# GroupNorm, attention and projection of 16 images: the last projection chunk's sum and store move into the next image, and ScalarE's queue issues the reads of moved tiles

## The diff under test

The sum of the last projection chunk moves from VectorE's step 63 to step 0 of the image after, and its store from the end of SyncE's list for an image to step 1 of the next; the waits for both stores at an image's end go, and a load of the residual waits for its buffer's earlier store from the first use on. TensorE's wait for a free ps_f bank now also holds for an image's first filler (fill_free is no longer cleared at its start). In steps with i % 4 == 2 the sum of a projection chunk stands ahead of the transpose. The two reads of moved tiles, with the wait for the scores, go from SyncE's list to the front of ScalarE's step with i % 4 == 1. The cast of h_hi tile 2 goes from step 41 to step 43.

```diff
--- before.py
+++ after.py
@@ -61,7 +61,7 @@
 GN_MEAN_SLOT, GN_VAR_SLOT = 18, 28
 NORM_SLOTS = [31, 33, 35]
 LAST_NORM_SLOT = 42
-H_HI_AT = {40: (0,), 41: (1, 2), 43: (3,)}
+H_HI_AT = {40: (0,), 41: (1,), 43: (2, 3)}
 H_LO_AT = {41: (0, 1), 43: (2, 3)}
 X_SLOTS = {17: 2, 39: 3}
 A_HI_SLOTS = [0, 1, 3, 13]
@@ -487,7 +487,7 @@
 
             def load_res(m, c):
                 s, uses = res_use(m, c)
-                if c >= RES:
+                if uses > 1:
                     sp.wait_ge(res_out[s], (uses - 1) * 16)
                 mt, half = c // 2, c % 2
                 sp.dma_start(res[:, s, :], x[m, mt * P128:(mt + 1) * P128, half * HALF:(half + 1) * HALF]
@@ -579,9 +579,6 @@
                         load_after(blocks.index(("qkv", j[0], j[1] // 2)))
                     if (c := proj_at(q - 1, has_prev, has_next)) is not None and c % 2 == 1:
                         load_after(blocks.index(("proj", c // 2)))
-                    if i % 4 == 1 and (i > 1 or p > 0 or has_prev):
-                        sp.wait_ge(scores_done, P * TILES + i + 3)
-                        read_turned((i // 4 - 1) % QUADS)
                     if (j := copy_at(q, has_next)) is not None:
                         if j[1] < 2:
                             copy_k(n * PAIRS + j[0], j[0] % 2, j[1])
@@ -589,6 +586,8 @@
                             move_q(n * PAIRS + j[0], j[0] % 2, j[1] - 4)
                     if (c := proj_at(q - 2, has_prev, has_next)) is not None:
                         store_res(n - 1, c)
+                    if q == 1 and n > 1:
+                        store_res(n - 2, PROJ - 1)
                     if not has_next and (k := found(LAST_W_LOADS, q)) is not None:
                         load_last_w(WRING + k)
                     if not has_next and (k := found(LAST_RES_LOADS, q)) is not None:
@@ -607,10 +606,6 @@
                     if (c := proj_at(q + 1, has_prev, has_next)) is not None:
                         load_res(n - 1, c)
                 if has_prev and has_next:
-                    store_res(n - 1, PROJ - 1)
-                    results = n * (16 * PROJ // RES)
-                    for s in range(RES):
-                        sp.wait_ge(res_out[s], results)
                     load_after(blocks.index(("proj", KT - 1)))
 
             over_images(sp, body)
@@ -775,7 +770,6 @@
                 transpose_v(0, piece)
 
             def body(n, has_prev, has_next):
-                fill_free[0] = None
                 o_free[0] = (v_lo_done, (n * PAIRS + 1) * PIECES)
                 blocks = block_list(has_prev, has_next)
                 for q in range(PAIRS * TILES):
@@ -853,6 +847,13 @@
                 nc.scalar.activation(prob[:, home(i), :], ps_s[:, i % 2, :], ACT.Exp, bias=nmax[:, i % 2:i % 2 + 1],
                                      accum_out=rsum[:, par, i:i + 1]).then_inc(exp_done, 1)
 
+            def read_turned(P, i):
+
+                act.wait_ge(scores_done, P * TILES + i + 3)
+                for half in range(2):
+                    src = p_scr[(i // 4 - 1) % QUADS, half * QUADS:(half + 1) * QUADS].rearrange("j t q x f -> (j t) (q x f)")
+                    act.dma_start(moved_half(pt_lo, half).bitcast(fp32), src).then_inc(pt_in[half], 16)
+
             def pt_hi_tile(P, i):
                 for half in range(2):
                     act.wait_ge(ptrans_done, 2 * array_tiles(P, i) + 1 + half)
@@ -944,6 +945,8 @@
                 for q in range(PAIRS * TILES):
                     p, i = q // TILES, q % TILES
                     P = n * PAIRS + p
+                    if i % 4 == 1 and (i > 1 or p > 0 or has_prev):
+                        read_turned(P, i)
                     if i + 1 < TILES:
                         exp_tile(P, p % 2, i + 1)
                     elif p < PAIRS - 1 or has_next:
@@ -1162,6 +1165,8 @@
                     P = n * PAIRS + p
                     if i == TILES - 1:
                         recip(P, p % 2)
+                    if i % 4 == 2 and (c := proj_at(q - 1, has_prev, has_next)) is not None:
+                        proj_out(n - 1, c)
                     if i % 4 == 2:
                         turn_tile(P, i + 1)
                     if i + 2 < TILES:
@@ -1172,6 +1177,8 @@
                         turn_tile(P, i + 1)
                     if not by_moves(i):
                         pt_lo_tile(P, i)
+                    if q == 0 and n > 1:
+                        proj_out(n - 2, PROJ - 1)
 
                     j = vt_at(q - 1, has_next)
                     if j is not None:
@@ -1191,7 +1198,7 @@
                         r_copy(P - 1)
                     if j is not None:
                         v_lo(n * PAIRS + j[0], j[0] % 2, j[1])
-                    if (c := proj_at(q - 1, has_prev, has_next)) is not None:
+                    if i % 4 != 2 and (c := proj_at(q - 1, has_prev, has_next)) is not None:
                         proj_out(n - 1, c)
                     if has_next:
                         if (k := found(STAT_SLOTS, q)) is not None:
@@ -1207,8 +1214,6 @@
                             h32_tile(n + 1, k)
                     if not has_prev and (k := found(PREP_SLOTS, q - 1)) is not None:
                         w_lo(WSTAGE + k)
-                    if q == PAIRS * TILES - 1 and (c := proj_at(q, has_prev, has_next)) is not None:
-                        proj_out(n - 1, c)
 
             over_images(dve, body)
             last_pair = PAIRS * N_IMG - 1
```

## The computation

```python
N, Cc, H, W = x.shape            # 16, 512, 32, 32
h = _group_norm(x, norm_w, norm_b)          # 32 groups
qkv = jnp.einsum('nchw,oc->nohw', h, qkv_w) + qkv_b[None, :, None, None]
q, k, v = jnp.split(qkv, 3, axis=1)         # each (N, 8, 64, 1024) after a reshape
...
attn = jax.nn.softmax(jnp.einsum('nhds,nhdt->nhst', q, k) * 64 ** (-0.5), axis=-1)
out = jnp.einsum('nhst,nhdt->nhds', attn, v).reshape(N, Cc, H, W)
out = jnp.einsum('nchw,oc->nohw', out, proj_w) + proj_b[None, :, None, None]
return out + x
```

## Where the time went without the edit

| | before |
|---|---|
| median of three runs | 3996.58 us |
| profiled execution | 3997.58 us |
| its span | 3995.8 us |
| TensorE matmul busy | 3909.0 us (98%) |
| TensorE weight load busy | 3392.4 us (85%) |
| VectorE busy | 3023.8 us (76%) |
| ScalarE busy | 2909.3 us (73%) |
| GpSimd busy | 2907.3 us (73%) |
| mean granted TensorE clock | 0.997 |
| data moved by DMA | 937.80 MB, mean 235 GB/s |

### Profiler output for the unedited kernel

The page is one execution under the profiler, slowest core; times in us unless marked ns, Lnnn a source line. Parts: engine busy times, 40 slices in busy tenths (PEclk is TensorE's granted clock), DMA queues, the critical chain, the costliest instruction groups (busy, mean ns, idle before and its releaser), DMA issues.

```text
span 3995.8 us, 65306 instructions
## 1 busy us (share of the span) xinstructions
PE 3909.0 (98%) x23168; PEld 3392.4 (85%) x23168; DVE 3023.8 (76%) x3908; ACT 2909.3 (73%) x4898; POOL 2907.3 (73%) x1865
## 2 busy tenths in 40 slices
PE   6999999999999999999999999999999999999998
PEld 5878888888888888888888888888888888888887
DVE  6777777777777777777777777777877777777775
ACT  5677777777777777777777777777777777777775
POOL 3677877677776777767777777777777777677773
PEclk9999999999999999999999999999999999999999
DMA  7778787887887878787877778878778787787786
GB/s 238 227 214 238 223 252 229 236 240 226 250 235 232 243 230 243 232 239 235 230 240 234 238 234 238 245 230 248 224 235 251 221 252 236 230 241 227 228 228 215
DMA packets 798868, 937.80 MB, mean 235 GB/s; under 512 B 62928, under 2 KB 596688, under 8 KB 798544
## 3 DMA queue, kind: packets, MB, share of 16 engines
q1 hardware_dynamic: 798544, 933.63, 79.2%
HBM read 521.81 MB, written 310.90 MB: 208 GB/s over the span
## 4 chain that ended last, share of the span: by engine, by line
PE 84%; DVE 5%; DMA 5%; ACT 3%; SPq 2%; issue 1%; POOL 0%; DVEq 0%; ACTq 0%; POOLq 0%
PE ps_f L657 29%; PE ps_o L749 22%; PE ps_s L728 21%; PE ps_t L712 10%; DVE nmax L1006 2%; DMA pt_lo<-p_scr 2%; DVE prob L1018 1%; PE ps_o L702 1%; DMA res<-x 1%; SPq L474 1%; DVE pt_lo L1012 1%; DMA p_scr<-prob 1%; ACT prob L853 1%; ACT h_hi L914 1%; DVE res L1103 0%
## 5 line engine op out<-in xcount | busy, mean ns | idle before, releaser
L1006 DVE TENSOR_REDUCE nmax<-ps_s 128x1 f32<-128x1024 f32 x1024 | 1242.1, 1213 | 740.0 <-PE ps_s L728 736.4
L1274 POOL TENSOR_TENSOR pt_lo<-pt_lo,pt_hi 128x1024 fp32r<-128x1024 f32 x512 | 1233.2, 2409 | 549.7 <-ACT pt_hi L866 522.4
L853 ACT ACTIVATE prob<-ps_s,nmax 128x1024 f32<-128x1024 f32 x1024 | 1146.4, 1120 | 196.2 <-DVE nmax L1006 166.7
L728 PE MATMUL ps_s<-K,Q 128*128 128x512 f32 x4096 | 1148.9, 402 | 14.9 <-ACT prob L853 13.3
L749 PE MATMUL ps_o<-pt_hi,V 128*128 128x256 f32 x4096 | 1045.1, 293 | 25.8 <-DVE V L1023 13.4
L657 PE MATMUL ps_f<-h_hi,w_ring 128*128 128x512 f32 x3024 | 1012.0, 396 | 0.0
L749 PE MATMUL ps_o<-pt_lo,V 128*128 128x256 f32 x4096 | 1011.1, 284 | 0.0
L861 ACT CAST pt_hi<-ps_t 128x512 fp32r<-128x512 f32 x1024 | 551.6, 590 | 590.1 <-PE ps_t L712 588.1
L728 PEld LDWEIGHTS ps_s<-K,Q 128*128 128x128 f32 x4096 | 733.0, 189 | 152.2 <-ACT prob L853 22.7
L749 PEld LDWEIGHTS ps_o<-pt_hi,V 128*128 128x128 f32 x4096 | 781.3, 191 | 89.1 <-DVE V L1023 51.5
L749 PEld LDWEIGHTS ps_o<-pt_lo,V 128*128 128x128 f32 x4096 | 786.6, 192 | 2.5
(11 more groups left out here) (104 smaller groups left out, 3343.0 us busy)
## 6 DMA issues: line engine op xcount, KB each, us to landing
p_scr<-prob SPq DMA_DIRECT2D x2048, 128.0 KB, 2.8
pt_lo<-p_scr SPq DMA_DIRECT2D x512, 512.0 KB, 4.3
w_ring<-w_scr SPq DMA_DIRECT2D x251, 512.0 KB, 4.8
K<-K SPq DMA_DIRECT2D x256, 256.0 KB, 5.0
x_t<-x SPq DMA_DIRECT2D x64, 512.0 KB, 5.0
Q<-kq SPq DMA_DIRECT2D x256, 128.0 KB, 2.4
R<-r_scr SPq DMA_DIRECT2D x128, 256.0 KB, 4.4
res<-x SPq DMA_DIRECT2D x120, 256.0 KB, 3.6
```

What stands on the lines that cost most here:

```text
L728: last = nc.tensor.matmul(ps_s[:, i % 2, half * HALF:(half + 1) * HALF], Q[:, par, hd, t * P128:(t + 1) * P128], keys, start=(hl == 0), st ...
L853: nc.scalar.activation(prob[:, home(i), :], ps_s[:, i % 2, :], ACT.Exp, bias=nmax[:, i % 2:i % 2 + 1], accum_out=rsum[:, par, i:i + 1]).th ...
L1006: nc.vector.tensor_reduce(nmax[:, i % 2:i % 2 + 1], ps_s[:, i % 2, :], AX, ALU.max, negate=True).then_inc(max_done, 1)
L1274: nc.gpsimd.tensor_tensor(moved_half(pt_lo, half), moved_half(pt_lo, half).bitcast(fp32), moved_half(pt_hi, half).bitcast(fp32), ALU.subtr ...
```

## Expected

TensorE, busy 98% of the span, was taken to bound the kernel. Reads adding 178 us less 35 us at image ends gave +143 us, or 4140 us; a little off for cheaper issues made 4130 us, range 3970 to 4190.

## Measured

Slower: a run takes 5.6% more time than it did.

The changed kernel takes 4218.52 us, the median of four runs (4217.64 to 4221.09), against 3995.31 us for the kernel before in runs beside it. The ratio is 1.0558, with a 95% interval of 1.0545 to 1.0571: 223 us slower. The forecast was slower, by 133 us, with an upper end of 4190 us.

A forecast was written before the change was run, and what follows sets the result against it.

The forecast's parts named there:

- the reads on ScalarE delay exp, VectorE's order and the product: Every fourth step: exp waits for scores and two issues, ending about 1511.0; VectorE's transpose and TensorE's product move 0.85 us.
- the term of 178 us: Reads ahead of exp in 255 fourth steps: 0.85 us delay, perhaps 0.15 to 0.25 absorbed, so 0.7 us each.
- an issue is as dear on ScalarE as on SyncE: Front of ScalarE's fourth steps: the two issues take SyncE's 0.79 us, from 1509.01 to 1509.80.
- the 10 us that I took off for cheaper issues: Whole kernel: a little off 4140 us, giving 4130, as issues may be cheaper on ScalarE.
- The rival that an issue holds ScalarE only 0.1 us: Fourth steps: exp ends by 1510.4, VectorE's order hardly moves, boundary gains 35 to 45 us, about 3955 us; faster: chance 0.19.
- the image's end gives 35 us: Fourteen image ends: VectorE's residual wait, 45.6 us in total, ends before VectorE asks; 35 us of it gained.
- the moved h_hi cast counts for nothing: Moving one h_hi cast by two steps was counted as nothing.

## Looking back

### Why the forecast had the right side and too small a size

**The main cause.** The kernel became 223 us slower because in every fourth step of ScalarE two DMA issues, of 0.33 and 0.46 us in the step shown, stand ahead of exp, on a chain on which TensorE has little or no spare time. With the reads back on SyncE the kernel took 3970.0 us, with them alone added to the kernel before it took 4245.4 us: 248 us either way. With the reads still issued by ScalarE but behind exp it took 3969.2 us. The loss is 248.5 us and the rest of the change, mostly the image's end, gives 27.5 back: 221 us, against the measured 223.

**That the reads on ScalarE delay exp, VectorE's order and the product.** Right. After the change the chain runs from the scores' end over the two issues, exp, transpose, subtraction and addition to TensorE's product, and TensorE's idle time ahead of the product rose from 25.8 to 233.4 us.

**Which part of it costs.** I put ScalarE's wait for the scores and the two issues together. With the wait alone in front of exp the kernel took 3988.4 us, 18.4 us more than without it; the issues bring the other 230 us. The wait is cheap since exp then runs beside VectorE's maximum (1.12 and 1.22 us, both from the scores' end), and the transpose stood behind that maximum anyway.

**How much a step loses.** This is the step that failed, the term of 178 us. I said that VectorE's transpose and all behind it move 0.85 us and that 0.15 to 0.25 us is absorbed, so 0.7 us in each of 255 steps. The runs give 248.5 / 255 = 0.97 us. Three things were off.

The delay is larger. VectorE's transpose starts 2.18 us behind the scores' end after the change and 1.17 us before it, so it moves 1.01 us. I took the two issues at SyncE's 0.79 us; with the gaps around them ScalarE's exp starts 0.94 us behind the scores' end where I had 0.82, and small gaps behind exp make up the rest.

A wait costs TensorE more than the idle time that it shows. Against the kernel with the reads on SyncE, TensorE's waits for VectorE ahead of the product rose from 23.1 to 231.3 us, 0.82 us a step, and its busy time from 3904.3 to 3939.1 us, 0.14 us a step, with no matmul more. The rows show one source of this: without a wait the product starts before the scores ahead of it end, in one step of the kernel before at 1513.33 against 1513.49:

```profile
1512.42 1.07 PE L728 MATMUL ps_s<-K,Q 128*128 128x512 f32 x4
...
1513.33 0.28 PE L749 MATMUL ps_o<-pt_hi,V 128*128 128x256 f32 x1
```

Behind a wait this overlap is gone, and it can be lost only once: of the 34.8 us 8.1 came with the wait ahead of exp, 25.0 with the first issue and 1.7 with the second. The sum had no term for it. That the lost overlap is all of the 34.8 us is not shown.

The slack is not the same in every step. I took it from a step in which only the addition to U stood ahead of the product, the running sum of the products. In 126 of the 255 steps VectorE's subtraction for a piece of V follows that addition, and in 63 the copy of R, the transposed reciprocals of the softmax's sums. There the waits rose by some 0.92 us a step, close to the 1.01; in the 66 others by some 0.5 us. I named the V steps as without slack and then did not price them apart, and I did not see the 63 with the copy of R at all. On the average of all steps the waits rose by 0.82 of the 1.01 us, so 0.19 us was absorbed, within what I had said: the average was right by two errors that cancel, and what made the term too small was the larger delay and the missing term for the busy time. The doses agree with the chain:

| ahead of exp | time, us | added, us | per step, us | transpose behind the scores' end in one step, us |
|---|---|---|---|---|
| nothing (reads on SyncE) | 3970.0 | | | 1.17 (kernel before) |
| the wait | 3988.4 | 18.4 | 0.07 | 1.27 |
| the wait and one issue | 4077.1 | 88.7 | 0.35 | 1.69 |
| the wait and both issues | 4218.5 | 141.4 | 0.55 | 2.18 |

The first issue moves the transpose 0.42 us and costs 0.35: a little slack is left, most of it in the 66 steps with the addition alone, where TensorE waited only 5 times. The second moves it 0.49 us in that step, 0.56 in the mean of all steps, and costs 0.55: no slack is left for it. My estimate took the same slack off in every step.

**That an issue is as dear on ScalarE as on SyncE.** Right, and the 10 us that I took off for cheaper issues were not there. The median of one is lower on ScalarE's queue (0.33 us against 0.43), but the second of a pair is longer there: in the steps shown the pair takes 0.81 us on ScalarE's queue and 0.79 us on SyncE's, and with the gaps it is 0.94 us from the scores' end to exp. The rival that an issue holds ScalarE only 0.1 us is refuted.

**That the image's end gives 35 us.** The mechanism was right and the size high. VectorE's wait for the residual fell from 45.6 to 0.8 us, and with that part of the change alone the kernel took 3975.5 us, 22 us less than before. A wait of VectorE counts only as far as TensorE runs out of work behind it; which part of the 45.6 us did is not shown apart.

**That the moved h_hi cast counts for nothing.** Not shown by itself. That cast and the projection sums that now stand ahead of VectorE's transpose together account for 27.5 - 22 = 5.5 us, which the intervals do not clearly set apart from nothing.

The Trainium skill, "DMA: Bandwidth & Descriptors", section "Issuing engines are not separate DMA queues", says that a second issuing engine saves only the sequencer's time to initiate. The traces agree: the reads land after a median of 4.3 us from SyncE and 4.2 us from ScalarE. The page calls that time usually small beside the DMA. Here the pair's 0.8 us stand beside 4.2 us to the landing, and they cost 6% of the kernel, because of what stands behind them in the issuing engine's list.

### What to carry to other kernels

A DMA issue moved to a computing engine is an instruction in that engine's list: find the instruction behind it, follow what waits for that one, and put the issue where the engine stands idle in any case. Here one call further down made the difference between 4218.5 and 3969.2 us. Price a delay on a chain by kind of step (what else stands in the chain there), not by the one step that was read. Where the weight loads wait on a chain while matmuls still run (here 0.4 us at V in the kernel before), take the slack there as nearly used up: the steps with V or R lost nine tenths of a further delay.

### What the runs showed of the hardware

ScalarE's queue issues a DMA while an activation ahead of it is still running. In the kernel with one issue on either side of exp, its timeline shows:

```profile
1506.74 0.33 ACTq L855 DMA_DIRECT2D pt_lo<-p_scr  x1
1507.16 1.12 ACT L847 ACTIVATE prob<-ps_s,nmax 128x1024 f32<-128x1024 f32 x1 [2.28 <-PE ps_s L723]
1507.21 0.37 ACTq L855 DMA_DIRECT2D pt_lo<-p_scr  x1
1508.18 0.19 ACT L847 ACTIVATION_READ_ACCUMULATOR prob<-ps_s,nmax 128x1 f32 x1
```

The issue behind exp starts 0.05 us after exp does and is over at 1507.58, while exp runs until 1508.28. The one ahead starts at 1506.74, and exp follows it at 1507.16, 0.42 us later. In this kernel an issue thus holds nothing up on ScalarE behind an activation whose waits are over, and holds the activation up by its length and a gap when it stands ahead of one.
